# Row normalisation, query projection and quantisation moved into the streaming block of a gated cross-attention kernel

## The diff under test

The first block is gone. Its work is done in the streaming block: VectorE normalises the rows ahead of chunk 0 and quantises the queries ahead of chunk 1; TensorE turns the rows, projects them and turns the queries around the projection of chunk 1, in the PSUM banks that the key transposes use; ScalarE's three activations stand between its copies of chunks 0 and 1. The buffers of the row work lie in the first key buffer, which is therefore cleared later, in six parts, by GpSimd, in its steps 6 to 11. The loads are issued in another order: x, chunk 0, key and value bias and weights, chunk 1, query weights and bias. Queries and scales are stored to HBM ahead of the load of chunk 5, and the scales are read back behind the last chunk.

```diff
-            wq = tensor(c, "wq", [128, 2, D], F32)
-            bq_bc = tensor(c, "bq_bc", [RT, D], F32)
-            xs = tensor(c, "xs", [RT, NRT, D], F32)
...
-            block = c.enter_context(nc.Block())
-
-            @block.sync
-            def _(sp):
-                sp.dma_start(x_sb[:, :, :], x_rows).then_inc(x_loaded, 16)
-                sp.dma_start(wq[:, :, :], Wq.rearrange("(c p) n -> p c n", p=128)).then_inc(wq_loaded, 16)
-                sp.dma_start(bq_bc[:, :], bq.partition_broadcast(RT)).then_inc(wq_loaded, 16)
-                sp.dma_start(wkv[:, :, :], Wkv.rearrange("(c p) n -> p c n", p=128)).then_inc(wkv_loaded, 16)
-                sp.dma_start(bkv_bc[:, :], bkv.partition_broadcast(KT)).then_inc(wkv_loaded, 16)
-                for n in range(2):
-                    load_chunk(sp, n)
-                sp.wait_ge(sqT_copied, 1)
-                sp.dma_start(sq_dram, sqT[:, :]).then_inc(sq_stored, 16)
-                sp.wait_ge(qT_copied, 1)
-                sp.dma_start(qT_dram.rearrange("(c p) r -> p c r", p=128), qT[:, :, :]).then_inc(qT_stored, 16)
-
-                sp.wait_ge(sq_stored, 16)
-                sp.wait_ge(qT_stored, 16)
...
+            spare = [0]
+
+            def early(p, n, dt):
+
+                words = n * (2 if dt == F32 else 1)
+                view = keys[0][0:p, spare[0]:spare[0] + words]
+                spare[0] += words
+                return view if dt == BF16 else view.bitcast(dt)
...
+            wq = by_halves(early(128, 2 * D, F32))
+            xs = by_rows(early(RT, NRT * D, F32))
+            xnT = by_halves(early(128, 2 * ROWS, F32))
+            q = by_rows(early(RT, NRT * D, F32))
+            qi16 = by_rows(early(RT, NRT * D, I16))
+            qi = by_rows(early(RT, NRT * D, BF16))
+            qT = by_halves(early(128, 2 * ROWS, BF16))
+            sqT = early(HEADS, ROWS, F32)
+            bq_bc = early(RT, D, F32)
+            mom = by_rows(early(RT, NRT * 11, F32))
+            am = early(RT, 3 * NRT * HEADS, F32).rearrange("p (k h) -> p k h", k=3)
...
+            q_ps = kT_ps[0:RT, :, :].rearrange("p a b -> p (a b)")
+            qT_ps = kT_ps[:, 1, 0:ROWS].bitcast(BF16).rearrange("p (h r) -> p h r", h=2)
...
@@ -355,8 +281,6 @@
             @block.sync
             def _(sp):
 
-                sp.dma_start(sq_rows[:, :], sq_dram.rearrange("h r -> (h r)").rearrange("(n p) -> n p", p=128)) \
-                    .then_inc(sq_loaded, 16)
                 q_src = qT_dram.rearrange("(g hh d) r -> hh d g r", hh=2, d=HD)
 
                 def store_context(n):
@@ -364,19 +288,35 @@
                     sp.dma_start(ctxT_dram.rearrange("c p k -> p c k")[:, :, n * CH:(n + 1) * CH], ctxT[n % 2]) \
                         .then_inc(ctxT_stored[n % 2], 16)
 
-                sp.wait_ge(pads_zero, 1)
+                sp.dma_start(x_sb[:, :, :], x_rows).then_inc(x_loaded, 16)
+                load_chunk(sp, 0)
+                sp.dma_start(bkv_bc[:, :], bkv.partition_broadcast(KT)).then_inc(wkv_loaded, 16)
+                sp.dma_start(wkv[:, :, :], Wkv.rearrange("(c p) n -> p c n", p=128)).then_inc(wkv_loaded, 16)
+                load_chunk(sp, 1)
+                sp.dma_start(wq, Wq.rearrange("(c p) n -> p c n", p=128)).then_inc(wq_loaded, 16)
+                sp.dma_start(bq_bc, bq.partition_broadcast(RT)).then_inc(wq_loaded, 16)
                 for n in range(2, NCH):
+                    if n == 5:
+                        sp.wait_ge(sqT_copied, 1)
+                        sp.dma_start(sq_dram, sqT).then_inc(sq_stored, 16)
+                        sp.wait_ge(qT_copied, 1)
+                        sp.dma_start(qT_dram.rearrange("(c p) r -> p c r", p=128), qT).then_inc(qT_stored, 16)
                     sp.wait_ge(cT_ready, n - 1)
                     load_chunk(sp, n)
                     store_context(n - 2)
                 for n in (NCH - 2, NCH - 1):
                     store_context(n)
+                sp.wait_ge(sq_stored, 16)
+                sp.dma_start(sq_rows[:, :], sq_dram.rearrange("h r -> (h r)").rearrange("(n p) -> n p", p=128)) \
+                    .then_inc(sq_loaded, 16)
+                sp.wait_ge(qT_stored, 16)
+                sp.wait_ge(pads_zero, 1)
                 for hh in range(2):
                     for s in range(3):
                         r = 64 * hh + HD * s
                         sp.dma_start(q_stat[r:r + HD, :, hh * ROWS:(hh + 1) * ROWS], q_src[hh]).then_inc(q_loaded, 16)
 
-                sp.wait_ge(pads_zero, 2)
+                sp.wait_ge(pads_zero, 1 + KEY_PARTS)
                 for b in range(2):
                     sp.wait_ge(k_stored[b], KDMA * NCH // 2)
                 load_keys(sp, 0, range(KSLICES))
@@ -403,12 +343,46 @@
                                              identf[0:KT, 0:KT])
                     m.then_inc(kT_ready, 1)
 
+                def turn_rows():
+                    pe.wait_ge(xn_ready, 1)
+                    for h in range(2):
+                        for j in range(NRT):
+                            m = pe.transpose(kT_ps[:, h, j * RT:(j + 1) * RT], xs[:, j, h * 128:(h + 1) * 128], identf[0:RT, 0:RT])
+                    m.then_inc(xT_ready, 1)
+
+                def project_rows():
+                    pe.wait_ge(xT_copied, 1)
+                    pe.wait_ge(wq_loaded, 32)
+                    for j in range(NRT):
+                        for h in range(2):
+                            m = pe.matmul(q_ps[:, j * D:(j + 1) * D], xnT[:, h, j * RT:(j + 1) * RT], wq[:, h, :],
+                                          start=(h == 0), stop=(h == 1))
+                    m.then_inc(q_ready, 1)
+
+                def turn_queries():
+                    pe.wait_ge(qi_ready, 1)
+                    for j in range(NRT):
+                        m = pe.transpose(kT_ps[0:HEADS, 0, j * RT:(j + 1) * RT], am[:, 1, j * HEADS:(j + 1) * HEADS], identf[0:RT, 0:RT])
+                    m.then_inc(sqT_ready, 1)
+                    for h in range(2):
+                        for j in range(NRT):
+                            m = pe.transpose(qT_ps[:, h, j * RT:(j + 1) * RT], qi[:, j, h * 128:(h + 1) * 128], identb[0:RT, 0:RT])
+                    m.then_inc(qT_ready, 1)
+                    pe.wait_ge(sqT_copied, 1)
+                    pe.wait_ge(qT_copied, 1)
+
+                pe.wait_ge(ident_ready, 2)
+                turn(0, 0, 0)
                 pe.wait_ge(wkv_loaded, 32)
-                turn(0, 0, 0)
 
                 def body(n, b, r, first=False, last=False):
+                    second = isinstance(n, int) and n == 1
+                    if second:
+                        turn_rows()
                     if not last:
                         turn(n + 1, 1 - b, r + b)
+                    if second:
+                        project_rows()
                     pe.wait_ge(cT_copied, n + 1)
 
                     for part in range(2):
@@ -429,6 +403,8 @@
                         if part == 0:
                             m.then_inc(k_ready, 1)
                     m.then_inc(kv_ready, 1)
+                    if second:
+                        turn_queries()
                     if not first:
                         turn_keys(n - 1, 1 - b)
 
@@ -461,12 +437,18 @@
                     nc.scalar.activation(ctxT[b], xT_ps[:, :, 0:CH], ACT.Copy).then_inc(cT_copied, 1)
 
                 def body(n, b, r, first=False, last=False):
+                    if isinstance(n, int) and n == 1:
+                        act.wait_ge(xT_ready, 1)
+                        nc.scalar.activation(xnT, kT_ps[:, :, 0:ROWS], ACT.Copy).then_inc(xT_copied, 1)
                     if not last:
                         copy_context(n + 1, 1 - b, r + b)
 
                     act.wait_ge(kv_ready, n + 1)
                     nc.scalar.activation(v_f32[:, bass.ds(n * KPC, KPC), :].rearrange("p t d -> p (t d)"),
                                          kv_ps[0:KT, 2:4, :].rearrange("p a b -> p (a b)"), ACT.Copy).then_inc(v_projected, 1)
+                    if isinstance(n, int) and n == 1:
+                        act.wait_ge(qT_ready, 1)
+                        nc.scalar.activation(qT, qT_ps, ACT.Copy).then_inc(qT_copied, 1)
                     if not first:
                         split(n - 1, 1 - b, r - 1 + b)
                     if not (isinstance(n, int) and n < 2):
@@ -488,6 +470,8 @@
                     nc.scalar.activation(k2[b], r1[b], ACT.Copy).then_inc(k2_ready, 1)
 
                 copy_context(0, 0, 0)
+                act.wait_ge(var_ready, 1)
+                nc.scalar.activation(mom[:, :, 9], mom[:, :, 8], ACT.Sqrt).then_inc(std_ready, 1)
                 body(0, 0, 0, first=True)
                 body(1, 1, 0)
                 body(2, 0, 1)
@@ -521,8 +505,24 @@
                     nc.gpsimd.tensor_tensor(v, v, bkv_bc[:, D:2 * D].unsqueeze(1).to_broadcast([KT, KPC, D]), ALU.add) \
                         .then_inc(v_biased, 1)
 
+                def clear_keys(i):
+
```

(60 more changed lines are left out.)

## What the kernel has to compute

```python
def _fq_sym(x, axis):
    s = jnp.max(jnp.abs(x), axis=axis, keepdims=True) / 127.0
    s = jnp.maximum(s, 1e-08)
    q = jnp.clip(jnp.round(x / s), -127.0, 127.0) * s
    return x + jax.lax.stop_gradient(q - x)
...
def _L0_xattn_ref(x, cond, Wq, bq, Wkv, bkv, Wp, bp):
    q = (x @ Wq + bq).reshape(1, B * N, H, hd)
    kv = (cond @ Wkv + bkv).reshape(1, -1, 2, H, hd)
    k, v = (kv[:, :, 0], kv[:, :, 1])
    ...
    q = jnp.transpose(q * scale, (0, 2, 1, 3))
    k = jnp.transpose(k, (0, 2, 1, 3))
    v = jnp.transpose(v, (0, 2, 1, 3))
    q = _fq_sym(q, axis=-1)
    k = _fq_sym(k, axis=-1)
    v = _fq_sym(v, axis=2)
    attn = jnp.einsum('bhqd,bhkd->bhqk', q, k)
    attn = jax.nn.softmax(attn.astype(jnp.float32), axis=-1)
    attn = _fq_unsigned(attn, axis=-1)
    out = jnp.einsum('bhqk,bhkd->bhqd', attn, v)
    ...
    return out @ Wp + bp
...
x = x + jnp.tanh(g_xattn[0]) * _L0_xattn_ref(_layernorm(x, axis=-1), ctx_2048, ...)
...
```

## The kernel as it stood

| quantity | before |
|---|---|
| median of 3 runs | 1308.41 us (1307.46 to 1308.86) |
| the profiled execution's own time | 1309.71 us |
| its span | 1308.0 us |
| TensorE busy | 1151.0 us (88%) |
| VectorE busy | 1128.9 us (86%) |
| ScalarE busy | 941.6 us (72%) |
| GpSimd busy | 894.8 us (68%) |
| mean granted TensorE clock | 0.941 |

### Profiler output for the unedited kernel

One profiled execution on the slowest core, in us unless ns is written; L12 is line 12 of the kernel. 1 busy time (PEld: TensorE's weight loads), 2 busy tenths in 40 slices (PEclk: granted clock), 3 DMA queues, 4 the chain that ended last, 5 costly groups with the idle time before them and its releaser, 6 DMA issues. The chain is left out here.

```text
span 1308.0 us, 30735 instructions
## 1 busy us (share of the span) xinstructions
PE 1151.0 (88%) x9967; PEld 695.7 (53%) x9967; DVE 1128.9 (86%) x1976; ACT 941.6 (72%) x1526; POOL 894.8 (68%) x798
## 2 busy tenths in 40 slices
PE   3999999808999999999999999999999999639954
PEld 2888888601555555555555555555555555424532
DVE  3588888889999999999999999999999999273346
ACT  1244444343999999999999999999999999521213
POOL 2054454662899999999999898999888888610100
PEclk8899999956999999999999999999999999868976
DMA  2355655545666666766767776776767655595900
GB/s 89 127 195 191 210 184 207 139 126 172 136 138 115 137 144 119 142 141 123 138 140 126 135 144 132 125 145 132 131 140 133 119 106 113 111 290 157 277 3 14
DMA packets 418864, 184.63 MB, mean 141 GB/s; under 512 B 376275, under 2 KB 405995, under 8 KB 418776
## 3 DMA queue, kind: packets, MB, share of 16 engines
q1 hardware_dynamic: 395736, 152.82, 54.0%
q10 hardware_dynamic: 19584, 18.44, 4.3%
q0 software_dynamic: 3456, 12.29, 3.8%
HBM read 63.04 MB, written 32.35 MB: 73 GB/s over the span
## 5 line engine op out<-in xcount | busy, mean ns | idle before, releaser
L894 ACT ACTIVATE probs<-x_ps,nbias,sq_tile 128x1000 uint8<-128x1000 f32 x672 | 785.8, 1198 | 25.3 <-PE x_ps L826 14.8
L914 DVE TENSOR_REDUCE mx<-m_ps 128x500 f32 (+1 forms) x1344 | 799.0, 668 | 5.0 <-PE m_ps L818 4.7
L798 POOL CAST probsT<-words 125x1024 bf16<-125x1024 uint8 x672 | 673.6, 1041 | 92.3 <-PE o_ps L838 53.5
L818 PE MATMUL m_ps<-keys,q_stat 128*128 128x500 bf16 x1344 | 488.2, 381 | 32.4 <-PEq L643 23.3
L826 PE MATMUL x_ps<-keys,q_stat 128*128 128x500 bf16 x1344 | 399.4, 379 | 18.4 <-ACT probs L894 12.2
L838 PEld LDWEIGHTS o_ps<-v_int,probsT 125*128 125x128 bf16 x5376 | 294.2, 96 | 198.5 <-POOL probsT L798 4.9
L838 PE MATMUL o_ps<-v_int,probsT 125*128 125x32 bf16 x5376 | 321.2, 177 | 4.6 <-POOL probsT L798 4.6
L818 PEld LDWEIGHTS m_ps<-keys,q_stat 128*128 (+1 forms) x1344 | 130.1, 97 | 178.4 <-DVE mx L914 89.7
L421 PE MATMUL kv_ps<-wkv,v_int 128*125 128x256 f32 x768 | 182.6, 381 | 0.0
L421 PEld LDWEIGHTS kv_ps<-wkv,v_int 128*125 128x125 f32 x768 | 136.0, 189 | 23.4 <-issue 0.4
L894 ACT ACTIVATION_READ_ACCUMULATOR probs<-x_ps,nbias,sq_tile (+1 forms) x672 | 144.4, 215 | 0.0
(11 more groups left out here) (219 smaller groups left out, 790.3 us busy)
## 6 DMA issues: line engine op xcount, KB each, us to landing
kT_split<-v_int ACTq DMA_DIRECT2D x72, 250.0 KB, 3.2
keys<-kT_split SPq DMA_DIRECT2D x240, 75.0 KB, 2.6
v_int<-in_ctx SPq DMA_DIRECT2D x24, 500.0 KB
ctxT<-v_int SPq DMA_DIRECT2D x24, 500.0 KB, 4.3
v_int<-ctxT SPq DMA_DIRECT2D x4, 1500.0 KB, 8.0
keys<-ctxT SPq DMA_DIRECT2D x4, 1500.0 KB, 15.2
v_int<-in_ctx POOLq DMA_DIRECT2D x12, 500.0 KB, 13.1
words<-probs SPq DMA_TRANSPOSE x336, 3.3
```

Source lines behind the costliest of these rows:

```text
L798: m = nc.gpsimd.tensor_copy(probsT[0:KT, u % RING, r, :, :], pairs[:, :, :, r])
L818: pe.matmul(m_ps[:, k % MB, 0:CH], q_flat[:, bass.ds(n * 128, 128)], keys[pair % 2][:, k * CH:(k + 1) * CH], start=True, stop=True).then_i ...
L894: nc.scalar.activation(probs[:, at:at + len(ks) * CH // BLK, 0:BLK].rearrange("p (a b) c -> p a b c", a=len(ks)), x_ps[:, k % XB:k % XB + ...
L914: nc.vector.tensor_reduce(mx[:, bass.ds(in_pair(n, pair), 1), k], m_ps[:, k % MB, 0:CH], AX_X, ALU.max).then_inc(max_ready, 1)
```

## Measured

Change in run time: -0.74%.

| quantity | before | after |
|---|---|---|
| median | 1308.47 us (1307.46 to 1308.86, 4 runs) | 1297.57 us (1295.62 to 1298.3, 4 runs) |
| ratio, 95% interval | | 0.9926 (0.9911 to 0.994) |
| span of the profiled execution | 1308.0 us | 1295.1 us |
| TensorE busy | 1151.0 us | 1149.4 us |
| VectorE busy | 1128.9 us | 1125.9 us |

The change made the kernel 10.9 us faster. The engines do nearly the same work, so the gain lies in when it is done. The first lines are from the timeline of the kernel after (start, busy time, engine, line, operation; the brackets hold the idle time before it and who ended it). They answer to the earlier trace rows.

What follows compares the result with a forecast made beforehand. The prediction took the kernel as bound first by the serial row chain before the stream, then by TensorE (9.00 of 9.00 us a chunk). A shift of 18.7 us less 9 given back takes 9.7 off: 1298.7 us, range 1294.5 to 1303.

Steps and rivals of the forecast that it cites:

- a shift of 18.7 us: Front of the stream: first projection starts at 18 us instead of 36.72, no longer waiting for the whole row chain.
- 9 us given back: Second chunk: row transposes, projection, query transposes, ScalarE's copies and a stand at the scales together cost 9 us.
- 9.7 us: Whole kernel: 18.7 us of shift less 9 us given back, carried unchanged to the stream's end.
- the second chunk's load bounds it, landing at 16 us: Stream front: first projection waits for the second chunk's load, landing at 16 us; after eight slow transposes it starts at 18.
- the new order: Load queue: query weights moved behind the second chunk, with that chunk's landing put at 16 us.
- The row transposes: Second chunk, TensorE: eight row transposes cost 1.0 us, judged by the key transposes.
- The projection: Second chunk, TensorE: 16 projection matmuls cost 3.6 to 6.4 us.
- The query transposes: Second chunk, TensorE: twelve query transposes cost 1.8 us.
- ScalarE's copies: Second chunk: ScalarE's copies add about 1 us of waiting.
- the stand at the scales: Second chunk: VectorE's 5.25 us query chain delays quantisation and the scales' copy, so TensorE stands for another 1 us.
- The memsets in the stream: Streaming block: six GpSimd key memsets may cost VectorE some time, but it has 1.6 us to spare in a chunk.
- The slower clock through the second chunk: Second and third chunks stay at lower clock; with memsets slowing VectorE, some 14 us more, 1312.5 us; chance of slower 0.03.

## Looking back

### Why the prediction was right

The forecast was 1298.7 us, within 1294.5 to 1303, by a shift of 18.7 us at the front of the stream less 9 us given back in its second chunk. The kernel took 1297.57 us, against 1308.47 before. The mechanism was right on both sides of the sum. That its 9.7 us came out as 9.8 at the third block is luck in part, as both sides were about 1 us too large: the shift measured 17.84 us and what is given back 8.02. One reason given for the shift was wrong.

**Main cause.** Before, the first projection of a chunk waited for the whole row chain of the first block and started at 36.72 us, though both chunks had been loaded by 18 us. After the change it waits for the second chunk's load, landed at 17.57 us, and starts at 19.26. That is 17.46 us won. TensorE then reached its upper clock a little sooner within the first projection (its groups of four matmuls took 1.92 and 1.64 us and then 1.03, before 1.92, 1.91 and 1.09 and then 1.03), which made it 17.84 us by the start of the second chunk's body. The row work put into the second chunk took 8.0 us back, and 9.8 us arrived at the third block. With the row work left out of the stream, that block started 7.93 us earlier still, and with the two chunk loads spread over more DMA engines it started 4.36 us earlier. Both sides of the sum were thus moved by themselves, and each carried over whole to the third block. In the total time they show less clearly: on one chip, against the changed kernel with its loads put back in the old order (1296.48 us), the medians are 4.8 and 3.1 us lower (1291.7 and 1293.4), and in the second case the ranges just meet.

**What the start waits for.** The step "the second chunk's load bounds it, landing at 16 us" had the right resource and a term 1.6 us too small: it landed at 17.57. In the sum this is the shift of 18.7 us, which measured 17.46 at the first projection. The forecast also leaned on the new order, with the query weights queued behind that chunk. This reason was wrong. With the loads back in the old order the chunk landed at 17.59 us and the ratio to before was the same, 0.9924 against 0.9926.

**What is given back.** The sum of 9 us was 1 us too large, and its terms erred in opposite directions. The row transposes were put at 1.0 us and took 0.93. The projection was put at 3.6 to 6.4 and took 3.71, as the clock was up by then. The query transposes were put at 1.8 us, their length in the first block, and took 0.94 (41.18 to 42.12 us). ScalarE's copies were to cost 1 us and cost 0.30: TensorE waited for the first, and the second lay within its wait for the scales. The one that was too small is the stand at the scales, put at 1 us: TensorE stood for 2.26 us, from 42.12 to 44.38. VectorE's query chain ran from 34.09 to 39.34 us, which pushed the chunk's quantisation to the end at 43.80, and only then were the scales copied out of the PSUM bank that the key transposes wait for.

**The memsets in the stream.** They were said to fit in VectorE's spare time, and they do: a chunk with one lasts 9.07 us, as one without, and TensorE is busy throughout.

**The other side.** The slower clock through the second chunk, which was named as the strongest way to a slower kernel, did not come. The eight row transposes at 28.19 us took 0.93 us, at the fast rate.

**What was not seen beforehand.** Of the 9.8 us, 3.0 could be had without any overlap. In the first block a 5.10 us memset on GpSimd held up a VectorE instruction of the row norm until its end, 3.29 us for what takes 0.17. With the memset alone moved into the stream, and all row work left in the first block, the kernel took 1303.66 us against 1305.95 on the same chip (ratio 0.9981, 0.9969 to 0.9993), and the third block started 3.02 us earlier. The sum contained this delay unnamed, since it takes the row chain as the trace shows it. The rest of the change is worth 6.8 us beyond that. How much it would be worth with the memset left at the front is not known, as it may hide that delay too.

**What stays open.** Whether the clearing could stay at the front of the changed kernel was not tried; the row buffers lie in the buffer that is cleared. Why 368 KB of query weights and bias, put ahead of the second chunk's load, did not delay it is not shown either. The profiled spans differ by 3.1 us more than the front explains, in blocks that the change left alone, and the medians by 1.1 us more. That part took between 1008.1 and 1011.2 us in all six profiles, in no order that the edits explain.

### What to carry to other kernels

When a serial prologue is moved beside a pipeline that one engine bounds, put down two numbers: when the next thing that the pipeline needs will be there, and the full length of the moved work on the bounding engine, waits included. Before you pay for an overlap, look in the prologue for a small instruction with a long duration that ends when another engine's large one does; here moving it gave 3.0 us by itself. After it, look at what bounds the new start: a load that kept a third of the DMA engines busy was split in two, and the third block started another 4.4 us earlier.

### What the runs showed of the hardware

- Loads of 125 partitions kept about a third of the DMA engines busy: in the changed kernel with its loads put back in the order of before, only the two chunk loads were under way from 10 to 14 us, at a share of 0.32 and 131 to 133 GB/s. Cut in 112 and 13 partitions, the same bytes went at a share of 1.01 to 1.05 and 264 to 290 GB/s together with their neighbours (8 to 12 us). The Trainium skill, page "DMA: Bandwidth & Descriptors", section "Why a DMA increments its semaphore by 16 and not by 1", says that a DMA's engines are the largest number up to 16 that divides the slowest dimension of both sides. By that rule 125 partitions go to 5 engines and 112 to 16, and the shares agree (5 of 16 is 0.31).
- A VectorE instruction on 112 x 4 f32 elements ended 0.03 us behind a 5.10 us GpSimd memset that had started before it, and took 3.29 us instead of 0.17. Four batch-norm statistics (112x256 f32, 1.41 us in all), run beside the same memset, and a reduction out of PSUM (125x1024 f32, 1.23 us) beside one of the stream's 0.93 us memsets, took as long as without. The Trainium skill, page "SBUF — State Buffer", section "SBUF: two separate sides", describes a port pair that VectorE and GpSimd share, which whoever starts first holds for its whole instruction, and which VectorE wants only for some of its instructions. The trace agrees with the hold until the end (9.97 and 9.94 us), and with only some instructions being held. Which form of the instruction takes the pair no run here separates.
- Ahead of TensorE's first recorded change of clock, the profile's column doesn't agree with the durations. After the change it shows 1.00 at 10 to 12 us, where eight f32 transposes took 1.90 us, the same as those at 31.94 us of before, in a stretch with a granted clock of 0.50; the eight at 28.96 us took 1.02. By the durations the engine ran at the lower of its two levels (1.2 GHz) at first and at the upper one (2.4 GHz) later.
